# Two-expert feed-forward on one Trainium2 core: sends mixed among the early output scatters, fewer scatters chained, and the handover between the two phases written in another order

## The chip, the cores and the metric

The kernel runs on one core of one Trainium2 chip. The metric is the device time of one execution in microseconds (us), the median of several executions. Profile times count from the first profiled instruction.

## What is computed

`x` has 12,500 rows of 256. A first layer adds the layer-normed rows times a sparse 256x256 matrix whose entries are set from the edges. The second part is a mixture of experts with eight experts, two for each row:

```python
x = x + _layernorm(x) @ zeros((d, d)).at[src, dst].set(edge_weight)
xn = _layernorm(_layernorm(x)) * gamma + beta
logits = xn @ Wr + br
top_vals, top_idx = top_k(logits, 2); w = softmax(top_vals)
for e in range(8):
    h = gelu(xn @ W1[e] + b1[e], approximate=False)
    y = y + (h @ W2[e] + b2[e]) * w_full[..., e, None]
x = x + y
```

## The kernel before

**Front.** The rows are worked in 14 groups of 7 tiles of 128 rows. For a group, ACT norms the tiles, PE turns them (`turn_x`) and multiplies them with the table (`edge_product`), DVE adds the result to `x` and takes the statistics for the second norm. One group later ACT norms again into `zg` (`z_norm`), PE turns that (`turn_z`), ACT copies it, and PE makes the logits (`logits`). DVE `route` picks two experts for each row; PE `ranks` counts the rows of each expert ahead of each row; DVE `place` turns that into the slot (`pos`) of each row. POOL `sends` then writes every row of the group, once for each of its two experts, to the DRAM array `slots`: 14 indirect DMAs a group. POOL works the groups in order, so the sends of group 12 come before anything of the second phase, and those of group 13 (`last_sends`) are mixed in.

**Pairs.** `slots` holds the rows sorted by expert. The second phase works 105 pairs of tiles (256 rows of one expert each). In a step PE turns the rows of pair j+2 (`turn_pair`, 4 transposes), makes the hidden layer of pair j+1 (`up`, 24 products) and the output of pair j (`down`, 24 products). ACT does `x_full`, `y_scale`, `gelu` and `h_high`; DVE `x_high`, `w_stage` (a copy of one expert's W1 into `w1s`), `x_low`, `h_low`, `meta`, `y_rows` and `y_bias`. SP loads the rows (`load_z`) after `meta` of the pair before, and `b2`. POOL `scatter_add` adds the scaled rows to `out` with two indirect DMAs.

A row of the output is added to by the pairs of its two experts, so two such pairs may not be in flight together. `turn_i` (from `since`, the slots since the start of the pair's expert) is 16 for the first three pairs of an expert: such a scatter waits until the three pairs before it have landed. This is called chained here. Where it is 0, the scatter waits only for older ones. Pairs 0 to 7 have a fixed 16. The output goes through four buffers (`YB`), so `y_rows(j)` on DVE waits for the scatter of pair j-4.

The first 24 pairs are known early (`early_tables`), from the counts after ten groups; these pairs need only the sends of the first ten groups. The tables of the others (`late_tiles`, `late_marks`, `late_tables`) are made inside steps 3 to 7. The inputs send 2,537 rows of the first ten groups to expert 0, which is 9 full pairs (pairs 0 to 8), and 1,867 to expert 1 (pairs 9 to 15), so that `since` is below its bound in pairs 9, 10 and 11.

The order on each engine is written by hand; engines meet at semaphores. BESIDE is the number of W2 pieces that ACT copies (`highs`) and DVE subtracts (`lows`) beside each group.

Of the kernel before, what the change touches and what calls it, by code (L numbers as in the profile page):

```python
# [11 lines left out]
ALU = mybir.AluOpType  # L12
# [36 lines left out]
POOL_LOWS = 12  # L49
BESIDE = [1] * 8 + [2] * 6  # L50
KNOWN = GROUPS - 4
# [5 lines left out]
YB = 4  # L57
# [58 lines left out]
def build(nc, x, src, dst, edge_weight, gamma, beta, Wr, br, W1, b1, W2, b2, out):  # L116
    ctx = ExitStack()
    with ctx:
# [283 lines left out]
        def _(sp):  # L402
# [94 lines left out]
            for u in range(UN):  # L497
                next_z(1, u)
            sp.wait_ge(blanked, 48)
            sp.wait_ge(tails_ready, 1)  # L500
            _, ends_at = nc.values_load_multi_w_load_instructions(
                tail_i[0:1, 0:E], engines=(sp.engine,), min_val=0, max_val=E * CAP,
                skip_runtime_bounds_check_because="an expert's rows end within its slots")
            for r in ends_at:
                sp.dma_start(slots[bass.ds(r, PAIR), :].rearrange("(n p) d -> p n d", p=P), filler[:, :, :]).then_inc(filled, 16)
            for i in range(2, EARLY // UN):
                for u in range(UN):
                    next_z(i, u)
            sp.wait_ge(tables_ready, 1)
            for b in range(RZ):  # L510
# [12 lines left out]
        def _(pool):  # L523
# [56 lines left out]
            def sends(g, b, full=True):  # L580
                wait_apart(pool, routed, g + 1, pool_passed)
                for s in range(G):
                    n = P if full or s < G - 1 else LAST
                    for k in range(2):
                        pool.indirect_dma_start(slots[:, :], bass.IndirectOffsetOnAxis(ap=pos[b][0:n, k, s:s + 1], axis=0),  # L585
                                                zg[b][0:n, s, :], None).then_inc(sent[b], 16)
                    yield
            for g in range(GROUPS - 1):
                for _ in sends(g, g % RZ):
                    pass  # L590
            last_sends = sends(GROUPS - 1, (GROUPS - 1) % RZ, full=False)

            def scatter_add(i, u):
                j = UN * i + u
                apart = 16 if isinstance(i, int) and i < 2 else pool.value_load(turn_i[0:1, bass.ds(j, 1)], min_val=0, max_val=16)
                for c in range(YB):
                    if c != u and (c < u or not isinstance(i, int) or i > 0):
                        for n in range(2):
                            wait_apart(pool, y_out[c][n], 16 * (i if c < u else i - 1) + apart, pool_passed)
                wait_apart(pool, yid_ready, j + 1, pool_passed)  # L600
                for n in range(2):
                    wait_apart(pool, y_ready, 2 * j + n + 1, pool_passed)
                    pool.indirect_dma_start(out[:, :], bass.IndirectOffsetOnAxis(ap=yid[u % MB][:, n:n + 1], axis=0),  # L603
                                            ysb[u % YB][:, n, :], None, compute_op=ALU.add).then_inc(y_out[u % YB][n], 16)
# [3 lines left out]
            for i in range(AHEAD):  # L608
                for u in range(UN):
                    scatter_add(i, u)  # L610
                    if UN * i + u >= 2:
                        next(last_sends, None)
            for _ in last_sends:
# [13 lines left out]
        def _(pe):  # L627
# [131 lines left out]
            for g in range(2, GROUPS):  # L759
                group(g, g % 2)  # L760
            pe.wait_ge(chosen_ready, GROUPS - 1)
            ranks(GROUPS - 2)

            def turn_pair(i, u):
# [66 lines left out]
            turn_pair(0, 1)  # L831
            group(GROUPS, 0, x_side=False, older=False)
            pe.wait_ge(early_tables_ready, 1)
            es = experts(nc, pe, tile_i[:, 0, :], 0)
            pe.wait_ge(zT_ready, NP * GROUPS)
            pe.wait_ge(low_pool, POOL_LOWS)
            pe.wait_ge(low_dve, len(PIECES) - POOL_LOWS)
            up(0, 0)
            for i in range(AHEAD):
                if i > 0:  # L840
                    es = experts(nc, pe, tile_i[:, 0, :], i)
                for u in range(UN):
                    pair_step(i, u, es)
# [11 lines left out]
        def _(dve):  # L855
# [319 lines left out]
            def early_tables():  # L1175
# [8 lines left out]
                t.did(v.tensor_scalar(tile_i[:, 0, 0:EARLY], tile_e[0:1, 0:EARLY], float(E - 1), None, ALU.min))  # L1184
                t.then(v.tensor_scalar(turn_i[:, 0:EARLY], since[:, 0:EARLY], float((YB - 1) * PAIR), 16.0, ALU.is_lt, ALU.mult))
                dve.sem_inc(early_tables_ready, 1)

            def group(g, b, first=False, last=False, loads=1):
# [54 lines left out]
                for _ in rsqrt(t, 0):  # L1243
                    fill(scales)
                    fill(router)
                t.wait()
# [15 lines left out]
            group(GROUPS - 1, 1, last=True)  # L1262
            for _ in place(GROUPS - 2, (GROUPS - 2) % RZ):
                pass

            def late_tiles():
# [139 lines left out]
            x_low(0, 0)  # L1406
            w_stage(0, 1, es[1])
            meta(0, 0)
            meta(0, 1)
# [34 lines left out]
        def _(act):  # L1444
# [161 lines left out]
            x_full(0, 0)  # L1606
            group(GROUPS, 0, x_side=False)
            nc.scalar.activation(first_gelu[:, :], ident[:, 0:1], ACT.Gelu)
# [44 lines left out]
```

## Time and profile before

| | |
|---|---|
| median of 3 runs | 999.34 us (999.25 to 999.64) |
| the profiled execution | 999.43 us |
| its span, first to last instruction | 997.7 us |
| busy PE / DVE / ACT / POOL | 892.1 / 769.6 / 666.0 / 600.1 us |
| mean granted clock of TensorE | 0.940 |

A busy share is a mean over two phases with different limits: the front lasts until about 301 us, the pairs run from about 318 us to the end. DMA issued by POOL goes through one software queue, that of SP and ACT through hardware queues.

### The profile page before, as it was taken

The page shows a single profiled execution, that of the slowest core. Times are in us where ns is not written, and L with a number is a line of the kernel's source. Part 1 is how long each engine was busy: PE and PEld are TensorE (multiplying, and loading weights), DVE is VectorE, ACT ScalarE, POOL GpSimd, SP SyncE. Part 2 cuts the span into 40 slices and gives each one's busy share as a digit, 9 for nine tenths or more (in the row PEclk, how much of TensorE's full clock was granted, in tenths as well). Part 3 has the DMA queues.
Part 4 walks back from the last instruction along what each step waited for, and adds up shares of the span by engine and source line. Part 5 has one row for each costly group of instructions (what it writes and reads, how often), then busy time and mean ns, then how long its engine had stood idle before and what let it go on. Part 6 is the DMA issues. An engine that isn't in the chain of part 4 may idle for free.

```text
span 997.7 us, 25565 instructions
## 1 busy us (share of the span) xinstructions
PE 892.1 (89%) x6732; PEld 852.6 (85%) x6733; DVE 769.6 (77%) x2403; ACT 666.0 (67%) x1424; POOL 600.1 (60%) x469
## 2 busy tenths in 40 slices
PE   2448989888887989989999999999999999999994
PEld 1237777777777989889999999999999999999994
DVE  6888899999976877577777777777777777777772
ACT  2526666676764866567777777777777777777772
POOL 4250677777777757675745474856555554656554
PEclk9688888989885999999999999999999999999997
DMA  7755575757545575555655565656655665655654
GB/s 231 248 172 137 171 239 183 240 185 232 195 156 166 135 190 123 113 95 107 117 102 107 106 115 108 117 105 114 106 108 102 108 110 97 116 103 104 111 98 47
DMA packets 116062, 137.68 MB, mean 138 GB/s; under 512 B 18456, under 2 KB 93760, under 8 KB 116012
## 3 DMA queue, kind: packets, MB, share of 16 engines
q0 software_dynamic: 39904, 53.56, 30.4%
q1 hardware_dynamic: 75800, 82.70, 29.6%
q10 hardware_dynamic: 308, 0.85, 0.3%
q8 instruction: 20, 0.33, 0.1%
q14 instruction: 30, 0.25, 0.1%
HBM read 64.64 MB, written 72.42 MB: 137 GB/s over the span
## 4 chain that ended last, share of the span: by engine, by line
PE 72%; ACT 7%; DVE 6%; issue 6%; DMA 5%; POOL 2%; POOLq 0%; DVEq 0%; ACTq 0%
PE psum L783 26%; PE psum L796 25%; PE psum L697 8%; PE psum L683 5%; DMA out_dram<-ysb,yid 4%; PE psum L770 4%; PE psum L709 3%; ACT zg L1489 2%; ACT arena_x L1485 2%; POOL out_dram L603 2%; PE psum L660 1%; ACT w2h L1446 1%; DMA arena_x<-in_dst_dram 1%; DVE rs_a L898 0%; DVE rs L901 0%
## 5 line engine op out<-in xcount | busy, mean ns | idle before, releaser
L603 POOL DMA_INDIRECT out_dram<-ysb,yid x210 | 369.0, 1757 | 257.1 <-ACT ysb L1591 108.7
L783 PE MATMUL psum<-xh,w1s 128*128 128x256 f32 x1680 | 318.8, 290 | 6.5 <-DVE xl L1354 3.8
L783 PEld LDWEIGHTS psum<-xh,w1s 128*128 128x128 f32 x1680 | 264.1, 194 | 7.8 <-ACT hl_whole L1576 5.8
L585 POOL DMA_INDIRECT slots<-zg,pos x196 | 200.8, 1025 | 91.6 <-issue 57.9
L783 PE MATMUL psum<-xl,w1s 128*128 128x256 f32 x840 | 239.2, 285 | 0.0
L796 PE MATMUL psum<-w2h,hl 128*128 x840 | 237.8, 283 | 0.0
L796 PE MATMUL psum<-w2l,hh 128*128 x840 | 237.7, 283 | 0.0
L796 PE MATMUL psum<-w2h,hh 128*128 x840 | 237.7, 283 | 0.0
L1566 ACT ACTIVATE xl_whole<-psum,bet,gam 128x256 f32<-128x256 f32 x210 | 107.2, 561 | 152.6 <-PE psum L770 151.0
L1576 ACT ACTIVATE hl_whole<-psum,b1T 128x256 f32<-128x256 f32 x420 | 173.8, 466 | 3.0 <-PE psum L783 3.0
L1365 DVE TENSOR_TENSOR hl<-hl_whole,hh 128x512 fp32r<-128x512 f32 x210 | 145.3, 692 | 37.0 <-ACT hh L1446 35.1
L783 PEld LDWEIGHTS psum<-xl,w1s 128*128 128x128 f32 x840 | 162.6, 194 | 0.0
L796 PEld LDWEIGHTS psum<-w2l,hh 128*128 128x128 f32 x840 | 161.3, 192 | 0.0
L796 PEld LDWEIGHTS psum<-w2h,hl 128*128 128x128 f32 x840 | 161.3, 192 | 0.0
L796 PEld LDWEIGHTS psum<-w2h,hh 128*128 128x128 f32 x840 | 161.3, 192 | 0.0
L1446 ACT ACTIVATE hh<-hl_whole 128x512 fp32r<-128x512 f32 x210 | 132.8, 632 | 6.7
L1359 DVE CAST w1s<-w 128x2048 fp32r x105 | 129.5, 1233 | 1.5 <-issue 0.8
L697 PE MATMUL psum<-table,arena_s 128*128 128x256 f32 x392 | 115.7, 444 | 13.2 <-DVE arena_s L1216 10.8
L1591 ACT ACTIVATE ysb<-ysb,ywt 128x256 f32<-128x256 f32 x210 | 95.0, 504 | 31.7 <-DVE ysb L1371 31.4
L1349 DVE CAST xh<-xl_whole 128x512 fp32r<-128x512 f32 x105 | 45.8, 436 | 77.7 <-ACT xl_whole L1566 75.6
L697 PEld LDWEIGHTS psum<-table,arena_s 128*128 128x128 f32 x392 | 83.3, 225 | 25.8 <-issue 11.2
L1446 ACT ACTIVATE arena_s<-psum 128x512 f32<-128x512 f32 (+3 forms) x89 | 47.5, 551 | 78.7 <-PE psum L683 60.3
(215 smaller groups left out, 1134.7 us busy)
## 6 DMA issues: line engine op xcount, KB each, us to landing
zin<-slots SPq DMA_DIRECT2D x105, 260.0 KB
b2row<-in_L_ffn_b_dram SPq DMA_DIRECT2D x105, 128.0 KB, 3.3
arena_x<-in_x_dram SPq DMA_DIRECT2D x14, 512.0 KB, 5.4
out_dram<-arena_s SPq DMA_DIRECT2D x14, 512.0 KB, 3.3
arena_x<-in_x_dram SPq DMA_DIRECT2D x13, 384.0 KB, 4.6
out_dram<-arena_s SPq DMA_DIRECT2D x13, 384.0 KB
w1raw<-in_L_ffn_W_dram SPq DMA_DIRECT2D x8, 512.0 KB, 7.8
w2raw<-in_L_ffn_W_dram SPq DMA_DIRECT2D x8, 512.0 KB, 13.5
```

The lines of the kernel that those rows point to most:

```text
L585: pool.indirect_dma_start(slots[:, :], bass.IndirectOffsetOnAxis(ap=pos[b][0:n, k, s:s + 1], axis=0), zg[b][0:n, s, :], None).then_inc(sen ...
L603: pool.indirect_dma_start(out[:, :], bass.IndirectOffsetOnAxis(ap=yid[u % MB][:, n:n + 1], axis=0), ysb[u % YB][:, n, :], None, compute_op ...
L683: last = nc.tensor.transpose(target[:, a * D + k * P:a * D + (k + 1) * P], source[:, s, k * P:(k + 1) * P], ident[:, :])
L697: last = nc.tensor.matmul(bank[2 + q % 2][:, a * D:(a + 1) * D], xT[q % 2][:, a * D + k * P:a * D + (k + 1) * P], table[:, k, :], start=(k ...
L783: last = nc.tensor.matmul(bank[2 + 2 * b + q][:, m * PAIR:(m + 1) * PAIR], w1s[b][:, w, k, hb * P:(hb + 1) * P], xs[b][:, k * PAIR:(k + 1) ...
L796: last = nc.tensor.matmul(bank[6 + b][:, n * D:(n + 1) * D], hs[:, k * PAIR + n * P:k * PAIR + (n + 1) * P], ws[:, bass.ds(e, 1), k, :].re ...
L1359: v.tensor_copy(w1s[b][:, :, :, :].rearrange("p w k h -> p (w k h)"), w1[:, bass.ds(e, 1), :, :, :].rearrange("p a w k h -> p (a w k h)")) ...
L1365: v.tensor_tensor(hl[b][:, half], hact[b][:, half], hh[b][:, half].bitcast(F32), ALU.subtract).then_inc(hl_ready, 1)
L1446: return nc.scalar.activation(out_, in_, ACT.Copy)
L1566: last = nc.scalar.activation(xf[b][:, k * PAIR:(k + 1) * PAIR], bank[b][:, k * PAIR:(k + 1) * PAIR], ACT.Identity, scale=gam[:, k:k + 1], ...
L1576: ins = nc.scalar.activation(hact[b][:, hb * PAIR:(hb + 1) * PAIR], bank[2 + 2 * b + q][:, m * PAIR:(m + 1) * PAIR], ACT.Gelu, bias=b1T[:, ...
L1591: nc.scalar.activation(ysb[u % YB][:, n, :], ysb[u % YB][:, n, :], ACT.Copy, scale=ywt[u % MB][:, n:n + 1]).then_inc(y_ready, 1)
```

## The change

- POOL: the sends of group 12 join those of group 13 in `last_sends`, now one DMA at a time. Four go ahead of scatter 0, three ahead of each of scatters 1 to 3, and two ahead of each later one.
- Scatters: only pairs 0 to 3 have the fixed 16. Pairs 4 to 7 read `turn_i`, which is now 0 for every pair of the first expert. Pair 4 still waits for pairs 1 to 3, as the count for these is a constant.
- SP: the eight writes of zeros behind each expert's rows (`tail`) no longer stand together ahead of the load of pair 8; one follows each of the loads of pairs 8 to 15.
- PE: after the last group `ranks(12)` no longer comes first. Both turns of pairs 0 and 1 do, then half of the z side of group 13, then `up(0, 0)`, then the other half, and then `ranks(12)`.
- DVE: in the last group `route` of group 12 no longer alternates with the steps of `rsqrt`, and `place(12)` comes after the first two copies of weights. `early_tables` has two more small operations. ACT makes `exp_gap(12)` after the z side of group 13.
- BESIDE: groups 6 and 7 get one more W2 piece each, the last group none in place of two.

```diff
-BESIDE = [1] * 8 + [2] * 6
+BESIDE = [1] * 6 + [2] * 7 + [0]
 KNOWN = GROUPS - 4
...
                 next_z(1, u)
...
             sp.wait_ge(tails_ready, 1)
-            _, ends_at = nc.values_load_multi_w_load_instructions(
-                tail_i[0:1, 0:E], engines=(sp.engine,), min_val=0, max_val=E * CAP,
-                skip_runtime_bounds_check_because="an expert's rows end within its slots")
-            for r in ends_at:
...
+            def tail(e):
+                r = sp.value_load(tail_i[0:1, e:e + 1], min_val=0, max_val=E * CAP)
                 sp.dma_start(slots[bass.ds(r, PAIR), :].rearrange("(n p) d -> p n d", p=P), filler[:, :, :]).then_inc(filled, 16)
...
                 for u in range(UN):
                     next_z(i, u)
+                    if i < 4:
+                        tail(UN * (i - 2) + u)
...
                     for k in range(2):
                         pool.indirect_dma_start(slots[:, :], bass.IndirectOffsetOnAxis(ap=pos[b][0:n, k, s:s + 1], axis=0),
...
-                    yield
-            for g in range(GROUPS - 1):
+                        yield
+            for g in range(GROUPS - 2):
                 for _ in sends(g, g % RZ):
...
-            last_sends = sends(GROUPS - 1, (GROUPS - 1) % RZ, full=False)
+            last_sends = itertools.chain(sends(GROUPS - 2, (GROUPS - 2) % RZ), sends(GROUPS - 1, (GROUPS - 1) % RZ, full=False))
...
             def scatter_add(i, u):
...
-                apart = 16 if isinstance(i, int) and i < 2 else pool.value_load(turn_i[0:1, bass.ds(j, 1)], min_val=0, max_val=16)
+                apart = 16 if isinstance(i, int) and i == 0 else pool.value_load(turn_i[0:1, bass.ds(j, 1)], min_val=0, max_val=16)
                 for c in range(YB):
                     if c != u and (c < u or not isinstance(i, int) or i > 0):
                         for n in range(2):
-                            wait_apart(pool, y_out[c][n], 16 * (i if c < u else i - 1) + apart, pool_passed)
+                            wait_apart(pool, y_out[c][n], 16 if c > u and isinstance(i, int) and i == 1 else 16 * (i if c < u else i - 1) + apart, pool_passed)
...
             for i in range(AHEAD):
                 for u in range(UN):
+                    for _ in range((4, 3, 3, 3)[u] if i == 0 else 2):
+                        next(last_sends, None)
                     scatter_add(i, u)
-                    if UN * i + u >= 2:
-                        next(last_sends, None)
...
-            pe.wait_ge(chosen_ready, GROUPS - 1)
-            ranks(GROUPS - 2)
...
             pe.wait_ge(xT_ready, NP * GROUPS)
             turn_pair(0, 0)
             turn_pair(0, 1)
-            group(GROUPS, 0, x_side=False, older=False)
             pe.wait_ge(early_tables_ready, 1)
             es = experts(nc, pe, tile_i[:, 0, :], 0)
-            pe.wait_ge(zT_ready, NP * GROUPS)
+            last = GROUPS - 1
+            turn_z(last, 0, last % RZ)
+            turn_z(last, 1, last % RZ)
+            logits(last, 0)
             pe.wait_ge(low_pool, POOL_LOWS)
             pe.wait_ge(low_dve, len(PIECES) - POOL_LOWS)
             up(0, 0)
+            turn_z(last, 2, last % RZ)
+            logits(last, 1)
+            turn_z(last, 3, last % RZ)
+            logits(last, 2)
+            logits(last, 3)
+            pe.wait_ge(chosen_ready, GROUPS - 1)
+            ranks(GROUPS - 2)
+            pe.wait_ge(zT_ready, NP * GROUPS)
...
-                t.then(v.tensor_scalar(turn_i[:, 0:EARLY], since[:, 0:EARLY], float((YB - 1) * PAIR), 16.0, ALU.is_lt, ALU.mult))
+                t.then(v.tensor_tensor(more_marks[0:1, 0:EARLY], since[:, 0:EARLY], pair_rows[0:1, 0:EARLY], ALU.not_equal))
+                t.did(v.tensor_scalar(since[:, 0:EARLY], since[:, 0:EARLY], float((YB - 1) * PAIR), 16.0, ALU.is_lt, ALU.mult))
+                t.wait()
+                t.then(v.tensor_tensor(turn_i[:, 0:EARLY], since[:, 0:EARLY], more_marks[0:1, 0:EARLY], ALU.mult))
                 dve.sem_inc(early_tables_ready, 1)
...
                 for _ in rsqrt(t, 0):
                     fill(scales)
-                    fill(router)
+                    if not last:
+                        fill(router)
                 t.wait()
                 shifts(0, z_scale_ready)
...
             group(GROUPS - 1, 1, last=True)
-            for _ in place(GROUPS - 2, (GROUPS - 2) % RZ):
-                pass
...
             x_high(0, 0)
             x_low(0, 0)
             w_stage(0, 1, es[1])
+            for _ in place(GROUPS - 2, (GROUPS - 2) % RZ):
+                pass
             meta(0, 0)
...
             x_full(0, 0)
-            group(GROUPS, 0, x_side=False)
+            group(GROUPS, 0, x_side=False, older=False)
+            exp_gap(GROUPS - 2)
             nc.scalar.activation(first_gelu[:, :], ident[:, 0:1], ACT.Gelu)
```

On PE at the handover, before: the end of the logits of group 12, `ranks(12)`, the turns of pairs 0 and 1 (from `zin`), the z side of group 13 (turns of `zg`, logits from `wrg`), and then `up(0, 0)`, whose first product reads `xh` and `w1s`.

```order
L716 MATMUL psum<-chosen,before 128x56 [waits chosen_ready]
L717 MATMUL psum<-earlier,onesb 128x56
L770 MATMUL psum<-ident,zin 128x128 [waits z_in0,xT_ready]
L770 MATMUL psum<-ident,zin 128x128 x3
...
L709 MATMUL psum<-wrg,arena_s 128x8 [waits zT_ready]
L709 MATMUL psum<-wrg,arena_s 128x8 x3
L683 MATMUL psum<-ident,zg 128x128 [waits z_ready]
L683 MATMUL psum<-ident,zg 128x128 x3
...
L709 MATMUL psum<-wrg,stage_more 128x8 [waits zT_ready]
L709 MATMUL psum<-wrg,stage_more 128x8
L90 TENSOR_LOAD tile_i [waits early_tables_ready]
L783 MATMUL psum<-xh,w1s 128x256 [waits w_staged,low_dve,xl_ready,low_pool,zT_ready]
```

The same place in the changed kernel:

```order
L769 MATMUL psum<-ident,zin 128x128 [waits z_in1]
L769 MATMUL psum<-ident,zin 128x128 x3
L90 TENSOR_LOAD tile_i [waits early_tables_ready]
...
L711 MATMUL psum<-wrg,arena_s 128x8 [waits zT_ready]
L711 MATMUL psum<-wrg,arena_s 128x8 x3
L782 MATMUL psum<-xh,w1s 128x256 [waits w_staged,xl_ready,low_dve,low_pool]
...
L782 MATMUL psum<-xl,w1s 128x256
L685 MATMUL psum<-ident,zg 128x128 [waits z_ready]
L685 MATMUL psum<-ident,zg 128x128 x3
L711 MATMUL psum<-wrg,stage_more 128x8 [waits zT_ready]
...
L718 MATMUL psum<-chosen,before 128x56 [waits chosen_ready]
L719 MATMUL psum<-earlier,onesb 128x56
L769 MATMUL psum<-ident,zin 128x128 [waits xf_ready,z_in0,zT_ready]
```

The two rank products moved from ahead of the turns of `zin` to the place behind the last logits, directly ahead of the turn of pair 2; the products of `up(0, 0)` now stand between the two halves of the z side.

On DVE, before: the two pieces of W2 (`w2l`), `place(12)` (from `rank` to the second `pos`), then the weights and inputs of pair 0, and `meta` of pair 0 (to `ywt`).

```order
L1057 TENSOR_TENSOR w2l<-w2raw,w2h 128x512 [waits w_high] x2
L1118 TENSOR_TENSOR rank<-psum,base_e 128x56 [waits rank_ready]
L1120 COPY chosen<-earlier 128x8
...
L1150 TENSOR_REDUCE pos<-tmp8b 128x7 [waits place_step]
L90 TENSOR_LOAD tile_i [waits low_dve,low_pool,w_high]
L1359 ISA
L1359 COPY w1s<-w 128x2048
L1349 CAST xh<-xl_whole 128x512 [waits xf_ready]
L1354 TENSOR_TENSOR xl<-xl_whole,xh 128x512 [waits xh_ready]
L1359 ISA
L1359 COPY w1s<-w 128x2048
```

In the changed kernel:

```order
L1119 TENSOR_SCALAR tok<-tok 128x7 [waits route_step]
L90 TENSOR_LOAD tile_i [waits low_dve,low_pool,w_high]
L1369 ISA
L1369 COPY w1s<-w 128x2048
L1359 CAST xh<-xl_whole 128x512 [waits xf_ready]
L1364 TENSOR_TENSOR xl<-xl_whole,xh 128x512 [waits xh_ready]
L1369 ISA
L1369 COPY w1s<-w 128x2048
L1127 TENSOR_TENSOR rank<-psum,base_e 128x56 [waits rank_ready]
...
L1159 TENSOR_REDUCE pos<-tmp8b 128x7 [waits place_step]
L1343 SCALAR_TENSOR_TENSOR wadd<-zin,tile_e 128x2 [waits z_in0]
```

`place(12)` moved behind the second copy of weights and stands directly ahead of `meta` of pair 0; the two pieces of W2 are gone from here.

On POOL, before: the last send of group 11 is followed by all 14 of group 12, and the first scatters come after them.

```order
L585 DMA slots<-zg,pos 104192x260 [waits routed]
L585 DMA slots<-zg,pos 104192x260 x13
L603 DMA out_dram<-ysb,yid 14548x256 [waits yid_ready,blanked,x1_out0,x1_out1,y_ready]
L603 DMA out_dram<-ysb,yid 14548x256 [waits y_ready]
L603 DMA out_dram<-ysb,yid 14548x256 [waits y_out0_0,y_out0_1,yid_ready,y_ready]
L603 DMA out_dram<-ysb,yid 14548x256 [waits y_ready]
L603 DMA out_dram<-ysb,yid 14548x256 [waits y_out0_0,y_out0_1,y_out1_0,y_out1_1,yid_ready,y_ready]
L603 DMA out_dram<-ysb,yid 14548x256 [waits y_ready]
```

In the changed kernel:

```order
L587 DMA slots<-zg,pos 104192x260 [waits routed,blanked,x1_out0,x1_out1]
L587 DMA slots<-zg,pos 104192x260 x3
L605 DMA out_dram<-ysb,yid 14548x256 [waits yid_ready,y_ready]
L605 DMA out_dram<-ysb,yid 14548x256 [waits y_ready]
L587 DMA slots<-zg,pos 104192x260 x3
L605 DMA out_dram<-ysb,yid 14548x256 [waits y_out0_0,y_out0_1,yid_ready,y_ready]
L605 DMA out_dram<-ysb,yid 14548x256 [waits y_ready]
L587 DMA slots<-zg,pos 104192x260 x3
```

Ten of the sends of group 12 moved behind scatter 0. Which later scatters wait for the one before is not seen in these rows, as the value is read from `turn_i` when the kernel runs.

## Rows read from the trace of the kernel before

**Rows 1.** Two windows: stretch, us, busy PE PEld DVE ACT POOL (x), clock, DMA, GB/s.

```profile
308.90:317.80 8.90, 8.85 (x42) 8.47 (x43) 4.71 (x13) 6.00 (x11) 7.22 (x6) 0.50 0.34 110
...
500.00:600.00 100.00, 100.00 (x842) 100.00 (x841) 76.14 (x162) 73.71 (x164) 56.92 (x34) 1.00 0.59 106
```

**Rows 2.** Timeline of PE at the handover: start, length, line, tiles, count [idle].

```profile
305.58 0.23 PE L716 MATMUL psum<-chosen,before 128*128 128x56 bf16 x1 [4.59 <-DVE earlier L1103]
...
305.68 1.94 PE L770 MATMUL psum<-ident,zin 128*128 128x128 f32 x8
...
317.81 0.77 PE L783 MATMUL psum<-xh,w1s 128*128 128x256 f32 x2
...
322.50 0.60 PE L770 MATMUL psum<-ident,zin 128*128 128x128 f32 x4
```

**Rows 3.** Timeline of PE in the early pairs: first instructions of steps.

```profile
362.90 1.11 PE L770 MATMUL psum<-ident,zin 128*128 128x128 f32 x4 [2.54 <-DMA zin<-slots]
...
371.31 0.66 PE L770 MATMUL psum<-ident,zin 128*128 128x128 f32 x4
...
427.04 0.50 PE L783 MATMUL psum<-xh,w1s 128*128 128x256 f32 x2 [2.60 <-DVE xl L1354]
...
442.92 0.50 PE L783 MATMUL psum<-xh,w1s 128*128 128x256 f32 x2 [1.16 <-ACT hl_whole L1576]
...
454.96 0.60 PE L770 MATMUL psum<-ident,zin 128*128 128x128 f32 x4
```

**Rows 4.** Timeline of DVE from 304 to 424 us.

```profile
304.81 0.27 DVE L906 SCALAR_TENSOR_TENSOR shift<-mv,rs 128x7 f32<-128x7 f32 x1
...
305.94 1.28 DVE L1057 TENSOR_TENSOR w2l<-w2raw,w2h 128x512 fp32r<-128x512 f32 x2
...
307.14 0.21 DVE L1118 TENSOR_TENSOR rank<-psum,base_e 128x56 f32<-128x56 f32 x1
...
309.20 0.21 DVE L1150 TENSOR_REDUCE pos<-tmp8b 128x7 uint32<-128x56 f32 x1
...
310.17 1.23 DVE L1359 CAST w1s<-w 128x2048 fp32r x1 [0.76 <-issue]
...
313.84 0.16 DVE L1337 TENSOR_TENSOR ywt<-wadd,zin 128x2 f32<-128x2 f32 x1
...
415.91 1.22 DVE L1359 CAST w1s<-w 128x2048 fp32r x1
...
423.93 0.17 DVE L1343 CAST yid<-yrow 128x2 uint32<-128x2 f32 x1 [3.82 <-DMA out_dram<-ysb,yid]
```

**Rows 5.** Timeline of SP's DMA issues.

```profile
314.22 0.37 SPq L465 DMA_DIRECT2D zin<-slots  x1
...
351.24 7.44 SPq L505 DMA_DIRECT2D slots<-filler  x8
...
359.77 0.37 SPq L465 DMA_DIRECT2D zin<-slots  x1
```

**Rows 6.** Timeline of POOL: sends (L585) and scatters (L603).

```profile
323.68 0.97 POOL L585 DMA_INDIRECT slots<-zg,pos  x1 [0.30 <-issue]
...
343.98 1.61 POOL L603 DMA_INDIRECT out_dram<-ysb,yid  x1 [0.30 <-issue]
...
401.52 1.74 POOL L603 DMA_INDIRECT out_dram<-ysb,yid  x1 [1.28 <-DVE yid L1343]
...
408.32 1.61 POOL L603 DMA_INDIRECT out_dram<-ysb,yid  x1 [0.30 <-issue]
...
416.19 2.45 POOL L603 DMA_INDIRECT out_dram<-ysb,yid  x1 [0.91 <-issue]
...
425.07 2.56 POOL L603 DMA_INDIRECT out_dram<-ysb,yid  x1 [4.55 <-DVE yid L1343]
...
433.09 1.68 POOL L603 DMA_INDIRECT out_dram<-ysb,yid  x1 [3.60 <-DVE yid L1343]
```

**Rows 7.** Timeline of ACT: the output of pair 0 scaled.

```profile
330.98 0.91 ACT L1591 ACTIVATE ysb<-ysb,ywt 128x256 f32<-128x256 f32 x2 [0.64 <-DVE ysb L1371]
```

## The prediction

> **What bounds the kernel now.** I read the windows first, to find where PE is full, then the timeline of PE for the places where it is not, and then those of the engines that it waits for. From 442 us to nearly the end PE never stops: in the window from 500 to 600 us it is busy for all of 100 us at full clock [rows 1], with 842 matmuls recorded. A step holds 24 + 24 + 4 = 52, so a step takes 6.18 us. Nothing in the change touches that stretch. The time can only move where PE is not full: in the front, at the handover to the pairs, and in the first 18 steps.
>
> I call T(j) the start of step j, that is of the turn of pair j+2. T(0) is 322.50 [rows 2], T(19) is 454.96 [rows 3]. Nineteen full steps would take 117.4 us, and these took 132.5: 15 us are lost. They go to three things.
> - At T(6) PE waits 2.54 us for the load of pair 8 [rows 3]. SP issued it at 359.77, behind the eight tail writes that held SP for 7.44 us from 351.24 [rows 5]. The pause costs twice: the next step took 371.31 - 362.90 = 8.41 us, 2.2 more than a full step, as the products behind it ran at half clock at first.
> - Small products for the tables add about 0.9 us up to step 7. T(6) came 3.3 us later than six full steps allow, 2.54 of it the wait. They stay.
> - The rest falls between T(12) and T(18), with waits such as 2.60 us at 427.04 and 1.16 us at 442.92 [rows 3]. The first one's releaser is `xl`, and DVE was late because it stood 3.82 us at `yid` until 423.93, until an output scatter had landed [rows 4]. POOL is late there: its first scatter went at 343.98, behind the 14 sends of group 12 that began at 323.68 [rows 6], while the output of pair 0 was ready at 330.98 + 0.91 = 331.9 [rows 7]. It starts 12 us behind and goes on in a chain.
>
> **The handover, part by part.** Before, PE stood 4.59 us until 305.58 for the counts of group 12 (so the last group ended at 301.0), turned pairs 0 and 1 in 1.94 us, worked the z side of group 13 until 317.8 with its clock at 0.50 of full [rows 1, 2], and made `up(0,0)` in 4.7 us. Now:
> - The turns of pairs 0 and 1 start at 301.0. The statistics of group 13 give `shift` about 0.7 us before the 304.81 of now [rows 4], since the route operations between them are gone. The first half of the z side ends about 309.
> - DVE ends its route at about 308, as those operations follow now (10 dependent ones, some 0.24 us each, estimated from the spacing in `place`: 11 operations in 2.3 us of which 0.5 is a wait). It no longer makes the two pieces of 1.28 us, nor `place` (307.14 to 309.41) [rows 4]. With the pause of 0.76 us, `w_stage` starts at 308.9 instead of 310.17, and `up(0,0)` about 2.4 us later, at 311.3 (317.81 before). At 4.7 us it ends at 316.0.
> - The second half of the z side was about 5.3 of the 8.9 us at half clock [rows 1]; behind the products I expect full clock for part of it, 3.5 us: 319.5.
> - Only then come `ranks(12)` on PE, and DVE is queued in `place(12)` for it. That is the wait which the change adds. Behind it on DVE stand `meta(0)` and `x_high(1)`; SP waits for `meta(0)` to load pair 2, and PE's step 0 begins with that pair. `place` takes 1.8 us without its wait, `meta` to `ywt` 0.6, SP issues 0.2 us after it (313.84 + 0.16 to 314.22 [rows 4, 5]) and a load needs 362.90 - 359.77 = 3.13 us to be used [rows 3, 5]. With 0.2 us to start, T(0) = 319.5 + 0.2 + 1.8 + 0.6 + 0.2 + 3.1 = 325.4, which is 2.9 later than before, PE having stood nearly 6 us. Where it was late before it was late for the logits; next it is late for its own input.
> - After such a pause the first step is as after T(6), 8.4 us. T(1) = 333.8; before, 322.50 + 6.18 = 328.7. The changed kernel is now 5.1 us behind.
>
> **The early pairs.** The tail writes: one issue is 7.44 / 8 = 0.93 us, beside a register load, and SP has several us of idle time in each step for it; I cost them at nothing. If that cover were gone, a load would come 1 to 2 us late, with 3 us of spare time. So the wait at T(6) and its slow step go: 4.7 us won back. Without other waits T(j) = 333.8 + 0.9 + 6.18 (j - 1), and T(17) is 433.6 and T(19) 444.8, 10.1 us ahead of before.
>
> Whether PE gets that depends on POOL. S(j) is the start of scatter j. The four sends ahead of it begin at 323.7 and end before it is wanted, so S(0) = T(1) + 3.2 = 337.0 (331.9 came 3.2 after T(1) before). That is 7 us earlier than 343.98.
> - S(1) to S(3) are chained, with three sends between. Chained periods that the rows show are 8.9 (416.19 to 425.07) and 8.0 (425.07 to 433.09); three sends of 1.3 us and two scatters of 1.9 to 2.1 fill about the same time. I take 8.4: S(3) = 362.2, and with 8.2 S(4) = 370.4.
> - Pairs 5 to 8 are no longer chained but hold two sends and a register load. The rows show 6.80 (401.52 to 408.32, no register load) and 7.87 (408.32 to 416.19, with it) [rows 6]. I take 7.8, near the second: S(8) = 401.6.
> - Pairs 9 to 11 begin expert 1 and are chained as before: 7.9, 8.9 and 8.0 give S(9) = 409.5, S(10) = 418.4, S(11) = 426.4. Before it was 433.09, so 6.7 us won.
> - The first product of step 17 came 442.92 - 433.09 = 9.8 us after S(11) [rows 3, 6], through the landing, `y_bias` and ACT. Now this asks for 436.2, while PE would be there at 434.0. PE waits 2.2 us. For S(8) to S(10) the same reckoning (at most 10.9 us, 427.04 - 416.19) leaves at most 1.5 us, at S(10), which would be a part of the same lag and not added to it.
> - Pairs 16 to 18 are chained too, but no sends are left by then, and none of it made PE wait before.
>
> T(19) = 444.8 + 2.2 = 447.0. A pause costs more than itself (above), so I add 1 us: 448.0, 7.0 us before 454.96.
>
> **The front.** Groups 6 and 7 get one piece more each on DVE, 0.64 us by 1.28 / 2 [rows 4], and one on ACT. The last group loses two, already counted on DVE. Nothing says that all of it shows: between 0 and 1.3 us; I take 0.4. The two operations in `early_tables` fall ahead of a wait of DVE for PE, nothing.
>
> **The sum.** 7.0 - 0.4 = 6.6 us. The profiled execution took 999.43, the median is 0.1 lower. Forecast: 992.8 us.
>
> **The rivals.**
> - *POOL keeps up.* If an unchained pair takes 6.8 + 0.4 us and the chained ones 8.0, S(11) is below 424 and no wait is left: T(19) = 444.8, time 989.7. For: 6.80 was measured. Against: that row holds no register load.
> - *POOL's work meets a copy in every pair.* The scatter at 416.19 took 2.45 us beside a `w_stage` at 415.91, that at 408.32 1.61 us [rows 4, 6]. A POOL that never rests meets one copy a pair, and perhaps the small ones too: 8.4 instead of 7.8 in four periods, and 0.3 in the chained ones, is 3.3 us: 996. For: both rows. Against: the 7.87 already holds such a meeting at its end, and the chained ones have idle time to hide it.
> - The Trainium skill, SBUF — State Buffer, section "SBUF: two separate sides", says that GpSimd cannot write the descriptors of its own DMAs while VectorE runs a copy in a two-port mode, and fully blocks until that is over. The pair of rows above agrees with it in direction, 0.84 us beside a copy of 1.22. By the page the full 1.22 us would be paid in each pair, and the sum would be near 996 as well.
> - *The sends stretch the chain: slower.* Sends and scatters share the software queue, and a chained scatter lands only behind what is queued ahead. If with three sends before it each of pairs 1 to 4 takes 11 us and the others 9, S(11) = 337 + 44 + 63 = 444, 11 us later than before, and PE follows: T(19) near 466, time 1009. It decides for slower from a mean period of 8.8 us over the eleven pairs, which gives S(11) = 433.8. For: the longest chained period, 8.9, is already above it. Against: of the others none is, and the landing of 7.7 us that it holds (416.19 to 423.93) followed the sends of one pair only.
> - *Pairs 5 to 8 stay chained* (the flag does not fall to 0). Then their periods are 8.4: S(11) later by 2.4, time 995.2. The rows give expert 0 nothing of this; its nine early pairs come from the inputs. Chance small.
> - *Handover worse:* T(0) above 328, as the load lands later beside the sends. Each us there moves S(0) and the end by one. With 5 us more the gain is near 1.6: no change.
>
> **How the numbers follow.** Forecast within 1.7 us (991 to 994.5): 0.45. POOL keeps up (989 to 991): 0.17. The copies, or the chain kept (994.5 to 997.3): 0.22. No change, from the handover or half the stretch: 0.09. Slower: 0.07. A measurement of this kernel tells 0.2%, 2 us, from no change. Faster is the first three and a bit: 0.85, the same 0.08, slower 0.07. The range 989.0 to 997.3 holds 8 in 10.
>
> **What the profile would show.** T(0) at 325 to 326 behind a PE wait for `zin` of some 5 us; `up(0,0)` from 311; the first scatter at 337; no wait for `zin` near step 6; no wait at the scatters of pairs 5 to 8, which follow each other in 7 to 8 us; scatter 11 at 426 and a PE wait of about 2 us in step 17; T(19) at 448. I am wrong if T(0) comes before 323, or if POOL's period beside two sends is not between 7 and 8.4 us, or if groups 6 and 7 move the end of the front by more than 1.3 us.

## The result, and the profile after

The changed kernel takes 992.61 us (median of 4 executions, 989.85 to 994.6), the one before 999.3 (4 executions). The ratio is 0.9934, 95% interval 0.9918 to 0.9950. In a later set, beside the last three experiments, it took 991.08 us (6 executions) beside 998.71 for the one before, ratio 0.9913 (0.9898 to 0.9928). The forecast was 992.8 us. The profiled execution of the changed kernel took 994.6 us, the longest of the four, with a span of 992.9 us (997.7 before).

PE at the handover in the changed kernel, as [rows 2] (start, length, engine, line, tiles, count, idle time before it):

```profile
304.36 2.10 PE L685 MATMUL psum<-ident,zg 128*128 128x128 f32 x8 [3.79 <-ACT zg L1501]
...
310.22 0.77 PE L782 MATMUL psum<-xh,w1s 128*128 128x256 f32 x2 [2.19 <-DVE xl L1364]
...
318.38 0.19 PE L718 MATMUL psum<-chosen,before 128*128 128x56 bf16 x1
...
323.81 1.08 PE L769 MATMUL psum<-ident,zin 128*128 128x128 f32 x4 [5.22 <-issue]
...
332.50 0.60 PE L769 MATMUL psum<-ident,zin 128*128 128x128 f32 x4
```

The turns of pairs 0 and 1 stand at 299.50 and PE then waits 3.79 us for the second norm, as it waited 4.59 us before for the counts. `up(0,0)` starts at 310.22, 7.6 us earlier than 317.81. But step 0 starts at 323.81 behind an idle time of 5.22 us, and lasts 8.69 us (to 332.50); the granted clock is 0.50 from its start until 328. It was to start at 325.4. DVE and SP show what it waits for, as [rows 4, 5]:

```profile
307.79 1.23 DVE L1369 CAST w1s<-w 128x2048 fp32r x1 [0.96 <-issue]
...
318.63 0.21 DVE L1127 TENSOR_TENSOR rank<-psum,base_e 128x56 f32<-128x56 f32 x1 [7.42 <-PE psum L719]
...
320.55 0.16 DVE L1347 TENSOR_TENSOR ywt<-wadd,zin 128x2 f32<-128x2 f32 x1
...
320.92 0.37 SPq L465 DMA_DIRECT2D zin<-slots  x1
```

`place(12)` begins with `rank` at 318.63, 7.42 us idle behind PE's rank products; `ywt` of pair 0 comes behind it at 320.55, and SP issues the load of pair 2 at 320.92. That is the chain that the prediction set up.

POOL in the changed kernel, as [rows 6]: scatters 0, 1, 4, 5, 8, 9, 10 and 11.

```profile
335.38 1.86 POOL L605 DMA_INDIRECT out_dram<-ysb,yid  x1 [5.48 <-ACT ysb L1603]
...
343.74 1.61 POOL L605 DMA_INDIRECT out_dram<-ysb,yid  x1 [0.30 <-issue]
...
371.27 1.61 POOL L605 DMA_INDIRECT out_dram<-ysb,yid  x1 [2.56 <-DMA out_dram<-ysb,yid]
...
378.35 1.62 POOL L605 DMA_INDIRECT out_dram<-ysb,yid  x1 [0.30 <-issue]
...
401.52 1.66 POOL L605 DMA_INDIRECT out_dram<-ysb,yid  x1 [0.30 <-issue]
...
410.29 2.57 POOL L605 DMA_INDIRECT out_dram<-ysb,yid  x1 [1.55 <-issue]
...
418.86 2.62 POOL L605 DMA_INDIRECT out_dram<-ysb,yid  x1 [1.56 <-DVE yid L1353]
...
427.02 1.69 POOL L605 DMA_INDIRECT out_dram<-ysb,yid  x1 [2.41 <-DVE yid L1353]
```

The first scatter starts at 335.38 when the output is scaled, 8.6 us earlier than 343.98. Scatter 4 comes 35.9 us later (chained; three sends each up to pair 3, two ahead of scatter 4), scatter 8 another 30.3 (pairs 5 to 8, not chained, two sends each), scatter 11 another 25.5 at 427.02, against 433.09. PE behind it, as [rows 3], and DVE at `yid` of pair 14:

```profile
426.11 0.17 DVE L1353 CAST yid<-yrow 128x2 uint32<-128x2 f32 x1 [3.15 <-DMA out_dram<-ysb,yid]
...
429.21 0.50 PE L782 MATMUL psum<-xh,w1s 128*128 128x256 f32 x2 [1.94 <-DVE xl L1364]
...
436.88 0.50 PE L782 MATMUL psum<-xh,w1s 128*128 128x256 f32 x2 [1.22 <-ACT hl_whole L1588]
...
448.93 0.60 PE L769 MATMUL psum<-ident,zin 128*128 128x128 f32 x4
...
587.03 0.50 PE L782 MATMUL psum<-xh,w1s 128*128 128x256 f32 x2 [1.17 <-ACT hl_whole L1588]
```

The wait for `zin` near step 6 is gone. Steps 16 and 17 wait 1.94 and 1.22 us. The row of DVE says why: `yid` of pair 14 needs the buffer of pair 10 and waits until scatter 10, which started at 418.86, has landed; `xl` for step 16 stands behind it on DVE. T(19) is 448.93, 6.0 us before 454.96. The end moved by 4.8 us only: PE has one more wait of 1.17 us at 587.03, which the trace before does not have. I write T(j) and S(j) as in the prediction: start of step j on PE, start of scatter j on POOL.

The profiled execution of the later set took 990.75 us. It has the same S(0), but S(11) is 2.5 us earlier, and PE waits once, 1.10 us in step 17:

```profile
335.29 1.86 POOL L605 DMA_INDIRECT out_dram<-ysb,yid  x1 [5.57 <-ACT ysb L1603]
...
424.55 1.70 POOL L605 DMA_INDIRECT out_dram<-ysb,yid  x1 [2.42 <-DVE yid L1353]
...
446.55 0.60 PE L769 MATMUL psum<-ident,zin 128*128 128x128 f32 x4
```

So a single S(11) or T(19) of one kernel can be 2.5 us off another execution of the same kernel.

### The profile page after: what moved, and what is told of

It is laid out like the page before. It is cut to its first block and busy times, and to the rows that moved or that the text cites. A ratio compares the mean times of both kernels' runs of the same rounds, so it can differ in the third digit from the quotient of the medians.

```text
span 992.9 us, 25605 instructions
## 1 busy us (share of the span) xinstructions
PE 887.1 (89%) x6732; PEld 849.4 (86%) x6733; DVE 772.4 (78%) x2405; ACT 666.4 (67%) x1424; POOL 609.8 (61%) x469
## 5 line engine op out<-in xcount | busy, mean ns | idle before, releaser
L605 POOL DMA_INDIRECT out_dram<-ysb,yid x210 | 376.1, 1791 | 242.5 <-ACT ysb L1603 99.5
L587 POOL DMA_INDIRECT slots<-zg,pos x196 | 203.4, 1038 | 91.7 <-issue 57.6
```

## The experiments

The theory is that the chain of scatters on POOL sets the end: only what moves S(11) moves it. The experiments ran in three sets of four kernels, each set beside the kernel before (medians there 998.25, 999.64 and 998.71 us). Ratios are to it within the set, and kernels of different sets are compared by them.

### One part of the change at a time

**Tail writes alone.**

```diff
+                    if i < 4:
+                        tail(UN * (i - 2) + u)
```

> The kernel before with one part of the change alone: a tail write after each of the loads of pairs 8 to 15, in place of eight together ahead of pair 8. Theory (POOL's chain of scatters bounds the early pairs): the wait of PE for zin at step 6 goes, but scatter 0 still starts at 344 and scatter 11 at about 433, so PE waits longer for xl in steps 12 to 17 and T(19) stays at 454 to 455: 999.3, within 1 us. Rival (the parts of the prediction add up as separate costs): the wait of 2.5 us and the slow step of 2.2 us are both won, 994.6.

Measured: 998.76 us, ratio 1.0008 (0.9995 to 1.0020). PE's wait for `zin` is gone, and POOL and PE go on as follows (scatter 11 on POOL, then two of PE's seven later waits):

```profile
345.91 1.66 POOL L605 DMA_INDIRECT out_dram<-ysb,yid  x1 [0.30 <-issue]
...
435.03 1.68 POOL L605 DMA_INDIRECT out_dram<-ysb,yid  x1 [3.67 <-DVE yid L1345]
...
428.90 0.50 PE L785 MATMUL psum<-xh,w1s 128*128 128x256 f32 x2 [2.36 <-DVE xl L1356]
...
437.25 0.49 PE L785 MATMUL psum<-xh,w1s 128*128 128x256 f32 x2 [1.90 <-DVE xl L1356]
```

S(0) is as late as before, S(11) at 435.03, and PE has waits of 2.36 and 1.90 us for `xl` instead. A wait of 2.54 us and its slow step were taken away, and all of it came back as other waits: T(6) is 2.7 us earlier than before and T(19), at 457.13, is not. The rival's 994.6 is excluded.

**POOL's part alone** (sends mixed, fewer chains; the second line of the wait and `turn_i` change with it).

```diff
+                    for _ in range((4, 3, 3, 3)[u] if i == 0 else 2):
+                        next(last_sends, None)
...
-                apart = 16 if isinstance(i, int) and i < 2 else ...
+                apart = 16 if isinstance(i, int) and i == 0 else ...
```

> The kernel before with the POOL part alone: the sends of group 12 mixed in, and only pairs 0 to 3 with a fixed 16, none of expert 0 chained. Handover, tail writes and BESIDE as before. Theory: scatter 0 starts at 332 as the output of pair 0 is ready, scatter 11 at about 421, PE no longer waits for POOL; the wait at step 6 stays. T(19) at 445.5, 9.4 us earlier than before: 990. Rival: POOL's part is worth what is left of the gain after tail writes and handover, 999.3 - 6.7 + 4.7 = 997.

Measured: 991.71 us, ratio 0.9937 (0.9923 to 0.9951): as much as the whole change in its first set. The first row is scatter 11, the other PE's wait at step 6:

```profile
421.09 1.60 POOL L603 DMA_INDIRECT out_dram<-ysb,yid  x1 [1.81 <-DMA out_dram<-ysb,yid]
...
363.25 1.11 PE L770 MATMUL psum<-ident,zin 128*128 128x128 f32 x4 [3.96 <-DMA zin<-slots]
```

S(11) is 12 us earlier than before, and PE has no wait for POOL behind it. Now the wait for `zin` costs, 3.96 us, as nothing later hides it. It is 1.4 us longer than the 2.54 of before; T(19) is 446.87 for the 445.5 expected, and the time 1.7 us above the 990 expected.

**The handover alone** (order on PE, `place(12)` later, route steps out of `rsqrt`, `exp_gap` later).

```diff
+            for _ in place(GROUPS - 2, (GROUPS - 2) % RZ):
+                pass
             meta(0, 0)
```

> The kernel before with the handover part alone (order on PE, place(12) later on DVE, no route steps within rsqrt, exp_gap later on ACT). Theory: step 0 starts about 3 us later with a slow step behind it, so PE is 5 us behind at T(1), but scatter 0 still starts at 344 behind the sends, so the end moves by less than 1 us: 999 to 1000. Rival (a loss at the handover is a loss at the end): 1004.

Measured: 999.01 us, ratio 1.0004 (0.9991 to 1.0017). Step 0 and step 1 of PE, and scatter 0:

```profile
326.31 1.09 PE L767 MATMUL psum<-ident,zin 128*128 128x128 f32 x4 [5.07 <-issue]
...
335.11 0.60 PE L767 MATMUL psum<-ident,zin 128*128 128x128 f32 x4
...
343.87 2.20 POOL L603 DMA_INDIRECT out_dram<-ysb,yid  x1 [0.30 <-issue]
```

T(1) is 6.4 us later than the 328.7 of before and S(0) is the same. A loss of 6 us at the handover costs nothing while POOL is behind.

**BESIDE alone.**

```diff
-BESIDE = [1] * 8 + [2] * 6
+BESIDE = [1] * 6 + [2] * 7 + [0]
```

> The kernel before with BESIDE of the change alone (groups 6 and 7 one W2 piece more, the last group none). Theory: the last group ends 1 to 2 us earlier, as in the changed kernel (299.5 for 301.0), and since scatter 0 still stands behind POOL's sends the time is that of before within 1 us. Rival (my first reckoning): the front ends 0.4 us later and the time is 0.4 us longer.

Measured: 1000.14 us, ratio 0.9998 (0.9986 to 1.0011). The last logits of the front (the first row; 300.39 before) come 2.8 us earlier, and scatter 0 does not:

```profile
297.63 0.59 PE L709 MATMUL psum<-wrg,stage_more 128*128 128x8 f32 x4
...
345.79 1.66 POOL L603 DMA_INDIRECT out_dram<-ysb,yid  x1 [0.30 <-issue]
```

### One part taken out of the change

**The old handover in the changed kernel.** The edit is the reverse of the handover part.

> The changed kernel with the handover of before (order on PE, DVE and ACT as before; sends mixed, tail writes spread, chains fewer and BESIDE as in the change). Theory: the handover costs the changed kernel about 5 us at T(1), and all of it shows as scatter 0 now follows the output of pair 0; without it S(0) is near 331, T(19) near 444, and the time is 4 to 5 us below the changed kernel: 988. Rival (the new handover helps, since up(0,0) starts 7 us earlier): 994 to 999, above the changed kernel.

Measured: 988.09 us, ratio 0.9897 (0.9878 to 0.9915). Scatters 0 and 11:

```profile
331.25 1.61 POOL L605 DMA_INDIRECT out_dram<-ysb,yid  x1 [2.64 <-ACT ysb L1596]
...
420.66 1.70 POOL L605 DMA_INDIRECT out_dram<-ysb,yid  x1 [2.54 <-DVE yid L1348]
```

S(0) is 4.1 us and S(11) 6.4 us earlier than in the changed kernel's first profile, and 4.0 and 3.9 us earlier than in its second. By the ratios the new handover costs 1.6 us (to 0.9913, the second set) to 3.7 us (to 0.9934, the first), less than the 4 to 5 expected; the intervals meet, so that it costs something rests on the medians and the profiles together. The rival, that starting `up(0,0)` 7 us earlier helps, is wrong: this kernel is not above the changed one.

**Chains of before in the changed kernel** (with the second line of the wait and `turn_i` of before).

```diff
-                apart = 16 if isinstance(i, int) and i == 0 else ...
+                apart = 16 if isinstance(i, int) and i < 2 else ...
```

> The changed kernel with the chains of before (pairs 0 to 7 wait for the scatters before them; early table of waits as before), everything else as in the change. Theory: pairs 5 to 8 follow each other in 8.3 us in place of 7.6, so scatter 11 starts 2 to 3 us later (429 to 430) and PE waits as much longer in steps 15 to 18: 995 to 996. Rival (the chains are what bounds, the mixing is worth nothing without this): 999.

Measured: 994.78 us, ratio 0.9952 (0.9933 to 0.9970).

**Sends of group 12 ahead, in the changed kernel** (the new lines stand behind `scatter_add`, and a send is two DMAs again, as before).

```diff
-                    for _ in range((4, 3, 3, 3)[u] if i == 0 else 2):
-                        next(last_sends, None)
+                    if UN * i + u >= 2:
+                        next(last_sends, None)
```

> The changed kernel with all 14 sends of group 12 ahead of scatter 0 as before (those of group 13 mixed in as before), everything else as in the change. Theory: scatter 0 starts at 342 to 343 in place of 335.4; the pairs up to 8 have fewer sends between them, so scatter 11 is at about 430, 3 us later than in the changed kernel: 995 to 996, and the part of the mixing is about as large as that of the chains. Rival (the late first scatter is all of it): 999.

Measured: 996.64 us, ratio 0.9974 (0.9960 to 0.9988). Scatter 11 of the one without fewer chains, then scatters 0 and 11 of the one without mixing:

```profile
429.27 1.71 POOL L605 DMA_INDIRECT out_dram<-ysb,yid  x1 [2.46 <-DVE yid L1350]
```

```profile
345.84 1.61 POOL L605 DMA_INDIRECT out_dram<-ysb,yid  x1 [0.30 <-issue]
...
431.79 1.67 POOL L605 DMA_INDIRECT out_dram<-ysb,yid  x1 [3.65 <-DVE yid L1353]
```

Against the changed kernel (0.9913 to 0.9934, from other sets) the chains are worth 2 to 4 us and the mixing 4 to 6. For the chains the interval meets that of the changed kernel's first set and not that of its second. Each rival said that the part left in is worth nothing without the one taken out, 999 us; both kernels are below that.

**BESIDE of before in the changed kernel.**

> The changed kernel with BESIDE of before. In the profiles so far the last logits of the front start at 299.3 to 300.5 with the old BESIDE and at 296.9 to 300.0 with the new, 1.9 us apart in the mean. Theory: in the changed kernel scatter 0 follows PE, so a later front is a later end: 2 us above the changed kernel. Rival (as in e7_beside, nothing of it shows): the same as the changed kernel.

Measured: 993.99 us, ratio 0.9941 (0.9924 to 0.9959), with 0.9913 for the changed kernel in the same set:

> The changed kernel once more, beside the other three: ratio 0.9918 to 0.995 as measured.

The new BESIDE is worth 2.8 us here by the ratios, though the intervals just meet; alone it was worth nothing. The front of all fourteen profiles agrees in the mean: the last logits start at 299.3 to 300.5 us in the five profiles with the old BESIDE, and at 296.9 to 300.0 in the nine with the new one, in the mean 1.7 us earlier. Last logits of both kernels:

```profile
300.48 0.59 PE L711 MATMUL psum<-wrg,stage_more 128*128 128x8 f32 x4
```

```profile
299.01 0.59 PE L711 MATMUL psum<-wrg,stage_more 128*128 128x8 f32 x4
```

### Past the change

**`meta` ahead of `place(12)`.**

```diff
+            meta(0, 0)
+            meta(0, 1)
             for _ in place(GROUPS - 2, (GROUPS - 2) % RZ):
                 pass
-            meta(0, 0)
-            meta(0, 1)
```

> The changed kernel with meta of pairs 0 and 1 ahead of place(12) on DVE, nothing else. SP can then load pair 2 some 8 us earlier. Theory: PE's wait for zin of 5.2 us ahead of step 0 goes; PE waits about 3 us for xl of pair 1 instead, as x_high(1) still stands behind place(12), so step 0's products start some 2 us earlier and S(0) and the end with them: 2 us below the changed kernel, ratio 0.991. Rival (PE is held by xl and by its clock as long as by zin): no gain over the changed kernel.

Measured: 988.28 us, ratio 0.9882 (0.9859 to 0.9904), more than the 0.991 expected. PE's first product of step 0, step 1, and scatter 11:

```profile
319.29 0.76 PE L782 MATMUL psum<-xh,w1s 128*128 128x256 f32 x2 [2.56 <-DVE xl L1364]
...
326.98 0.60 PE L769 MATMUL psum<-ident,zin 128*128 128x128 f32 x4
...
421.83 1.70 POOL L605 DMA_INDIRECT out_dram<-ysb,yid  x1 [2.59 <-DVE yid L1353]
```

Step 0 no longer waits for `zin`; its products wait 2.56 us for `xl`. From the last logits (296.87 in this profile) to T(1) it is 30.1 us, against 33.45 in the changed kernel (299.05 to 332.50): 3.3 us won at the handover. The rest of the difference of the profiles is the earlier front of this execution.

**`place(12)` behind the inputs of pair 1.** The same, with `place(12)` behind `x_low(0, 1)`.

> The changed kernel with place(12) on DVE behind x_low of pair 1, so that both meta of pairs 0 and 1 and the inputs of pair 1 go ahead of it. The wait of e8_meta_first for xl of 2.56 us shrinks by the 1.8 us that place takes: step 0's products start 1 to 2 us earlier than there, the end as much: 0.9865 to 0.988 of before. Rival (ACT's x_full of pair 1 is what is late, not DVE): as e8_meta_first, 0.988.

Measured: 986.97 us, ratio 0.9882 (0.9864 to 0.9900). The wait for `xl` is the same 2.56 us:

```profile
322.38 0.47 PE L782 MATMUL psum<-xh,w1s 128*128 128x256 f32 x2 [2.56 <-DVE xl L1364]
```

DVE's `x_high` of pair 1 now stands ahead of `place(12)` and waits for ACT:

```profile
321.08 0.43 DVE L1359 CAST xh<-xl_whole 128x512 fp32r<-128x512 f32 x1 [7.96 <-ACT xl_whole L1578]
```

The time is level with the kernel above (both 0.9882), and these two are the best of all that ran, some 3 to 5 us below the changed kernel. So the rival holds: ACT's `x_full` of pair 1 is late, which stands behind the last logits and a table load, and DVE's `place` was in its shadow.

**Eight sends ahead of scatter 0.**

```diff
-                    for _ in range((4, 3, 3, 3)[u] if i == 0 else 2):
+                    for _ in range((8, 3, 3, 3)[u] if i == 0 else 2):
```

> e9_place_last with eight sends ahead of scatter 0 in place of four (POOL stood idle for 5.5 us there), then three and two as in the change. Theory (POOL's scatters bound steps 12 to 18 still): four sends fewer stand between pairs 4 and 11, scatter 11 starts 3 to 5 us earlier relative to the steps, and PE's waits of 2.1 and 1.4 us at steps 16 and 17 go, with the slow step behind them: 3 to 4 us below e9_place_last, 0.983 to 0.985. Rival (the chained pairs 9 to 11 alone cause the waits): no gain.

Measured: 992.15 us, ratio 0.9921 (0.9906 to 0.9937). That is 4 us above `place(12)` last, not 3 to 4 below. Scatters 0, 8 and 11:

```profile
335.21 1.62 POOL L605 DMA_INDIRECT out_dram<-ysb,yid  x1 [0.30 <-issue]
...
401.39 1.64 POOL L605 DMA_INDIRECT out_dram<-ysb,yid  x1 [0.30 <-issue]
...
426.78 1.67 POOL L605 DMA_INDIRECT out_dram<-ysb,yid  x1 [4.02 <-DVE yid L1353]
```

The same three in the kernel with four sends ahead:

```profile
332.57 1.86 POOL L605 DMA_INDIRECT out_dram<-ysb,yid  x1 [1.93 <-ACT ysb L1603]
...
398.02 1.62 POOL L605 DMA_INDIRECT out_dram<-ysb,yid  x1 [0.30 <-issue]
...
420.78 1.70 POOL L605 DMA_INDIRECT out_dram<-ysb,yid  x1 [2.30 <-DVE yid L1353]
```

Two mistakes of mine. POOL's idle time ahead of scatter 0 was no longer 5.5 us in that kernel, as its scatter 0 is earlier, so four more sends made S(0) 2.6 us later. And the sends taken away at the other end stood ahead of scatters 9 to 11, which wait for the landing before them in any case. That S(11) - S(8) grew from 22.8 to 25.4 us with fewer sends in it is not explained by this. Part of it is in the rows: the six scatters of pairs 8 to 10 took 11.9 us on POOL, against 10.2 with four sends ahead. The largest share is the first of pair 10, here in both kernels:

```profile
418.33 2.56 POOL L605 DMA_INDIRECT out_dram<-ysb,yid  x1 [4.22 <-DVE yid L1353]
```

```profile
413.57 1.64 POOL L605 DMA_INDIRECT out_dram<-ysb,yid  x1 [0.99 <-DVE yid L1353]
```

The one of 2.56 us started 0.10 us behind a copy of weights on DVE, the other 0.03 us behind one, and there the copy took longer (1.29 us for 1.22). The other 0.9 us stay open.

### The law behind them

Four buffers later, the landing of a scatter lets DVE, and then PE, go on. Where PE waited for POOL, T(19) came 21.9 to 22.2 us after S(11): 454.96 after 433.09 before, 448.93 after 427.02 in the change, 442.6 after 420.66 with the old handover, 453.74 after 431.79 without mixing. This holds in eleven of the fourteen profiles. The other three have no such wait: POOL's part alone has 25.8 us (446.87 after 421.09), and in the handover alone and `place(12)` last PE and POOL arrive together.

## Why the prediction was right, and where its steps were off

The mechanism was right, but that the number came within 0.2 us of the first measurement (1.7 of the later one) is in part luck: one sum in it is wrong by 1.1 us, the front was forecast later and came earlier, and errors in the periods of the scatters partly cancel.

- **POOL is the bound of steps 12 to 18, and S(11) sets the end:** shown, by the tail writes, the handover and BESIDE alone, which change PE's time by 2 to 6 us and the end by nothing that their intervals can tell (1 to 2 us), and by POOL's part alone, which moves S(11) by 12 us and the time by 6.
- **A slip in the sum:** from T(1) = 333.8, 0.9 and 18 steps of 6.18 us, T(19) is 445.9, not 444.8. With its own terms the prediction would have come to T(19) = 449.1 and 993.9 us instead of 992.8. That is inside its range, and further from both measurements (992.61 and 991.08).
- **Handover:** the added wait for `zin` was forecast at nearly 6 us and was 5.22; T(0) 325.4, measured 323.81. Counted from the end of the front, it was 24.4 forecast (325.4 - 301.0) and 24.2 measured (323.81 - 299.6). T(1) 333.8, measured 332.50.
- **The tail writes cost nothing in their new places:** right, no load was late. That their gain could only show with POOL moved was in the reckoning, but it was not said that it would be nothing alone. The slow step behind the wait was sized at 2.2 us of clock. Step 6 still takes 6.92 us without the wait (364.00 to 370.92), as small products for the tables stand in it, so 0.7 us of the 2.2 could not be won.
- **S(0) 337.0, measured 335.38. S(4) 370.4, measured 371.27:** pairs 1 to 4 took 9.0 us each, not 8.35. This term was too small, by 2.5 us (8.8 us each in the second profile). Ahead of scatter 1 POOL is idle for 0.30 us only, so it was not the chain that set the pace there but the sends and scatters themselves; scatter 4 did wait 2.56 us for a landing.
- **S(8) 401.6, measured 401.52:** the pairs without a chain took 7.6 us and not 7.8, 1 us less. The reason given for 7.8 was wrong: the pair of 6.80 us was said to hold no register load and that of 7.87 to hold one. But in the kernel before, pair 8 reads `turn_i` too, and its scatter at 408.32 stands 0.30 us behind the send. In the changed kernel scatters 5 and 8, which read it, also show 0.30. The 0.91 us ahead of 416.19 belong to pair 9, which is chained. So that 7.8 came near is luck, and the argument against the first rival (POOL keeps up), that the row of 6.80 holds no register load, does not hold.
- **S(11) 426.4, measured 427.02,** and 424.55 in the second profile: 0.6 us is less than two executions of this kernel differ by.
- **PE's wait behind S(11) 2.2 us, and 1 us for the clock:** the waits were 1.94 us in step 16, behind the landing of scatter 10, and 1.22 in step 17. From T(16) to T(19) 3.7 us were lost against full steps, for the 3.2 forecast. In the second profile it was one wait of 1.10 us.
- **The front failed.** The prediction said "between 0 and 1.3 us; I take 0.4" later. It came 1.3 us earlier in this profile. In the experiments the new BESIDE brings the last logits 1.5 us (in the changed kernel) to 2.8 us (alone) earlier, 1.7 in the mean of all profiles. The step counted what two more pieces cost in groups 6 and 7 and said of the last group's that they were "already counted on DVE"; it left out the two copies on ACT ahead of the norms of the last group, which are gone. That these copies are the cause was not measured by itself; that BESIDE is, was.
- **Where the compensation is:** with the 0.4 us for the front, T(19) was forecast at 448.4 and is 448.93. S(0) came 2.0 us before its 337.4; S(0) to S(11) took 91.6 us instead of 89.4, and S(11) to T(19) 21.9 instead of 21.6 (22.7 without the slip). In the second profile S(0) to S(11) took 89.3, and T(19) is 446.55. Behind T(19) the first profile lost another 1.2 us, which no step named: the steady part was taken as free of waits, and it is not in each execution.
- **Rivals:** POOL did not keep up. Copies beside POOL's scatters did lengthen them, here the one at 410.29 with 2.57 us and the one at 418.86 with 2.62, against 1.61. The copy beside the first:

```profile
410.14 1.22 DVE L1369 CAST w1s<-w 128x2048 fp32r x1
```

It had 1.07 us left when the scatter started, and the scatter took 0.96 us more; at 418.86 it was 1.11 left (copy at 418.75) and 1.01 more, and before, at 416.19, 0.94 left and 0.84 more. So what such a meeting cost was nearly what was left of the copy. The unchained pairs stayed at 7.6 us, below the 8.4 of that rival. The page SBUF — State Buffer of the Trainium skill, section "SBUF: two separate sides", says that GpSimd can't write its DMAs' descriptors while VectorE copies in a two-port mode; the 1.0 us more of each of these two agrees with it. The 996 us worked out from the full 1.22 us in every pair did not come. The chains of pairs 5 to 7 did go; pair 8 had none before.

## What to carry to other kernels

When an engine off the main path is behind by more than one buffer ring can hold, every gain on the main path is paid back as a wait for it, and every loss there is free; time each edit again once that engine has been moved. Two of the edits moved nothing before and 2 to 4 us after: BESIDE won them, the new handover lost them. When work is moved into idle time ahead of an instruction, take the idle time from a profile of the kernel that will hold it, and ask what the work stood beside where it came from: taken from beside a wait, it wins nothing.

## What was not expected of the hardware

The wait of 1.17 us at 587.03 in the long steady part came in three of the fourteen profiles (1.2, 1.0 and 0.8 us), always in a kernel with the fewer chains, though nothing there was changed. Nine of the fourteen kernels have the fewer chains, so that may be chance. Ahead of the one at 587.03 DVE stood 1.65 us at `yid`, until 583.18, for the landing of a scatter, as in the early pairs. Executions also differ more than a measurement in one set first showed: the kernel before had 999.25 to 999.64 in three executions and 995.92 to 1002.85 in the 63 of the later sets. At the front a single profile is good to some 1.5 us: in the nine profiles with the new BESIDE the last logits started between 296.9 and 300.0 us.
